# Second self-attention of a six-stage transformer kernel: the softmax's sums and scaling moved behind the value product

**Trace summary.** One profiled execution on the slowest core, in us unless ns is written; L12 is line 12 of the kernel. 1 busy time (PEld: TensorE's weight loads), 2 busy tenths in 40 slices (PEclk: granted clock), 3 DMA queues, 4 the chain that ended last, 5 costly groups with the idle time before them and its releaser, 6 DMA issues.

```text
span 935.6 us, 13472 instructions
## 1 busy us (share of the span) xinstructions
PE 833.7 (89%) x5214; PEld 666.9 (71%) x5214; DVE 626.8 (67%) x1112; ACT 397.6 (42%) x732; POOL 300.2 (32%) x244
## 2 busy tenths in 40 slices
PE   7988255689889999996899999988988999999998
PEld 5555134574568888885788988875667489898988
DVE  6565979849868888864465555638885284939391
ACT  3324523222357777751665554732533450404040
POOL 3021496002442111112565555614500502323210
PEclk8999676788999999998999999998995999999999
DMA  9940000039158999937142333200000401111001
GB/s 343 416 157 1 0 1 1 1 116 421 29 198 317 348 324 340 345 72 250 52 158 113 113 114 114 91 1 26 1 1 7 174 0 47 46 46 46 1 1 46
DMA packets 23585, 114.08 MB, mean 122 GB/s; under 512 B 2497, under 2 KB 9953, under 8 KB 11745
## 3 DMA queue, kind: packets, MB, share of 16 engines
q1 hardware_dynamic: 20450, 109.02, 31.0%
q0 software_dynamic: 3072, 4.20, 2.3%
HBM read 107.97 MB, written 5.24 MB: 121 GB/s over the span
## 4 chain that ended last, share of the span: by engine, by line
PE 71%; DVE 19%; ACT 4%; issue 3%; POOL 2%; DMA 1%; ACTq 0%; DVEq 0%; POOLq 0%
PE bank L132 35%; PE bank L1461 6%; PE bank L1163 3%; DVE arena L894 3%; POOL arena L837 2%; PE bank L549 2%; PE bank L1436 2%; DVE f_hT_hi L1958 2%; PE bank L614 2%; DVE arena L893 2%; PE bank L587 2%; PE bank L1497 2%; PE bank L1507 2%; PE bank L1825 1%; PE bank L273 1%
## 5 line engine op out<-in xcount | busy, mean ns | idle before, releaser
L1263 DVE TENSOR_TENSOR we_lo<-arena,we_hi 128x1024 fp32r<-128x1024 f32 x80 | 96.1, 1219 | 21.5 <-ACT we_hi L1214 21.5
L1919 ACT ACTIVATE arena<-bank,bcol 128x512 f32<-128x512 f32 x64 | 44.0, 689 | 114.4 <-PE bank L132 88.3
L1214 ACT ACTIVATE we_hi<-arena 128x1024 fp32r<-128x1024 f32 x80 | 80.8, 1055 | 0.0
L132 PE MATMUL bank<-f_w_lo,f_hT_hi 128*128 128x256 f32 x256 | 72.4, 283 | 0.0
L132 PE MATMUL bank<-f_w_hi,f_hT_hi 128*128 128x256 f32 x256 | 72.4, 283 | 0.0
L132 PE MATMUL bank<-f_w_hi,f_hT_lo 128*128 128x256 f32 x256 | 72.3, 283 | 0.0
L1810 POOL CAST f_w_hi<-arena 128x2048 fp32r<-128x2048 f32 x8 | 16.0, 1995 | 171.1 <-DMA arena<-in_f_w 60.3
L1388 POOL DMA_INDIRECT acc_rows<-w_even,arena x16 | 26.6, 1664 | 126.8 <-DMA acc_rows<-w_even,arena 98.8
L273 PE MATMUL bank<-const 128*128 128x256 f32 x160 | 41.7, 424 | 25.7 <-DVE arena L894 21.0
L1461 PE MATMUL bank<-arena 128*128 128x257 f32 x256 | 62.5, 387 | 1.0 <-DVE arena L1667 0.9
L1960 DVE TENSOR_TENSOR f_hT_lo<-arena,f_hT_hi 128x512 fp32r<-128x512 f32 x64 | 57.2, 894 | 2.2
(11 more groups left out here) (277 smaller groups left out, 2303.9 us busy)
## 6 DMA issues: line engine op xcount, KB each, us to landing
arena<-in_ctxT SPq DMA_DIRECT2D x16, 1028.0 KB, 8.6
arena<-in_ctx SPq DMA_DIRECT2D x16, 1024.0 KB
arena<-in_we_g SPq DMA_DIRECT2D x16, 1024.0 KB, 8.1
arena<-in_we_u SPq DMA_DIRECT2D x16, 1024.0 KB, 10.6
arena<-in_we_d SPq DMA_DIRECT2D x16, 1024.0 KB, 5.8
arena<-in_f_w SPq DMA_DIRECT2D x8, 1024.0 KB, 4.9
arena<-in_ctx_last SPq DMA_DIRECT2D x8, 512.0 KB
w_odd<-in_w SPq DMA_DIRECT2D x1, 2048.0 KB, 21.3
```

Of the source, the lines that this page charges most:

```text
L132: r = pe.matmul(o, lhsT[i][at_l], rhs[j][at_r], start=(start and n == 0), stop=(stop and n == 2))
L1214: act.activation(we_part(we_hi[e % 2], i), we_part(we[e % 3], i), ACT.Copy).then_inc(c_whi, 1)
L1263: dve.tensor_tensor(we_part(we_lo[e % 3], i), we_part(we[e % 3], i), we_part(we_hi[e % 2], i).bitcast(F32), ALU.subtract).then_inc(c_wlo, 1)
L1919: act.activation(f_tmp[c % 2], bank[c % 4][:, :], ACT.Gelu, bias=bcol[:, K_BE1 + e * 8 + m:K_BE1 + e * 8 + m + 1]).then_inc(f_gel, 1)
```

**Timings so far.**

| | before |
| --- | --- |
| time, median of 3 runs | 934.69 us (934.13 to 938.02) |
| profiled execution: its time, and its span | 937.44 us, 935.6 us |
| mean granted TensorE clock, of full speed | 0.938 |
| busy over the span: TensorE, VectorE, ScalarE, GpSimd | 89%, 67%, 42%, 32% |
| 661 to 674 us: TensorE, VectorE busy, clock | 13.00 us, 11.30 us, 1.00 |
| 674 to 691 us: TensorE, VectorE busy, clock | 16.70 us, 15.57 us, 1.00 |
| 691 to 707 us: TensorE, VectorE busy, clock | 10.55 us, 11.53 us, 0.79 |
| 707 to 721 us: TensorE, VectorE busy, clock | 13.76 us, 4.26 us, 0.51 |
| sum of a row of probabilities (L948), scaling of one (L950), VectorE, 8 of each | 682 ns, 692 ns |
| copy of a value product out of bank 6 (L693), ScalarE, 8 | 382 ns |

**Computes.**

```python
def _L1_attn_ref(x, Wq, Wk, Wv, Wo):
    ...
    B, N, D = x.shape                       # 32, 32, 256
    H = NUM_HEADS                           # 16
    d_k = D // H                            # 16
    ...
    Q, K, V = (proj(Wq), proj(Wk), proj(Wv))
    cos, sin = _rope_tables(N, d_k, x.dtype)
    Q = _apply_rope(Q, cos, sin)
    K = _apply_rope(K, cos, sin)
    scores = jnp.einsum('bhnd,bhmd->bhnm', Q, K) / jnp.sqrt(jnp.asarray(d_k, x.dtype))
    causal = jnp.tril(jnp.ones((N, N), dtype=bool))
    scores = jnp.where(causal, scores, -jnp.inf)
    attn = jax.nn.softmax(scores, axis=-1)
    out = jnp.einsum('bhnm,bhmd->bhnd', attn, V)
    out = out.transpose(0, 2, 1, 3).reshape(B, N, D)
    return jnp.einsum('oi,bni->bno', Wo, out)
...
x = x + _L1_attn_ref(_layernorm(x, axis=-1), L1_attn_Wq, L1_attn_Wk, L1_attn_Wv, L1_attn_Wo)
x = x + _L1_ffn_ref(_layernorm(x, axis=-1), ...)
```

**Modification.** The exponentials go to TensorE as they are. For each group, four products of the turned probabilities with a matrix of ones (`head_ones`, 128 x 64, one block of 16 columns for each head of four) put each head's row sums into bank 7, one copy in each of the head's 16 channels. VectorE inverts these 128 x 256 sums and multiplies the value product by them on its way from bank 6 to `yT`, which ScalarE did by a plain copy before. `normalize` is gone, and so is the `exp` semaphore; the queues of VectorE and ScalarE are ordered anew.

```diff
--- before.py
+++ after.py
@@ -521,8 +521,11 @@
         SELF_SEMS = ("proj", "k_out", "q_out", "v", "v_out", "vx", "kx_act", "kx_dve", "s",
                      "lowered", "probs", "turn", "turned", "av", "y", "out", "added")
         self_sems = {k: {s: sem(f"{n}_{s}") for s in SELF_SEMS + more}
-                     for k, n, more in ((1, "b", ("s_out", "sorted", "carried", "flagged")), (4, "e", ("rope", "exp")))}
+                     for k, n, more in ((1, "b", ("s_out", "sorted", "carried", "flagged")), (4, "e", ("rope", "summed")))}
         stat = small[:, 0:G * H]
+        SUM_BANK = 7
+        head_ones = small[:, 192:192 + QH * HD]
+        head_sums = small[:, 256:256 + D]
         bq_scaled = small[:, 128:128 + DT]
         stat_b = stat[:, :, None].broadcast_to([P, G * H, L])
 
@@ -607,6 +610,12 @@
                     pe.wait_ge(q["vx"], g // 4 + 4)
                 if g >= 1:
                     pe.wait_ge(q["y"], g)
+                if k == 4:
+                    for m in range(NQ):
+                        r, kk = (m % 2) * 64, m // 2
+                        i = pe.matmul(bank[SUM_BANK][r:r + 64, kk * P:kk * P + P], head_ones,
+                                      pT[g % 2][:, m, :], start=True, stop=True)
+                    i.then_inc(q["summed"], 1)
                 for b in range(BG):
                     for m in range(NQ):
                         r, kk = (m % 2) * 64, m // 2
@@ -799,21 +808,16 @@
             def exps(g):
 
                 act.wait_ge(q["lowered"], g + 1)
-                act.activation(S[:, g, :], S[:, g, :], ACT.Exp, scale=HD ** -0.5).then_inc(q["exp"], 1)
+                act.activation(S[:, g, :], S[:, g, :], ACT.Exp, scale=HD ** -0.5).then_inc(q["probs"], 1)
 
             for g in range(4):
                 exps(g)
             keys_queries(1)
-            act_attend(act, q, 0, 4)
+            for g in range(4):
+                act_turned(act, q, g)
             act.wait_ge(q["rope"], 12)
             act_spread_keys(act, q, 0, 1)
-            for g in range(4, G + 3):
-                if g < G:
-                    exps(g)
-                if 4 <= g - 2 < G:
-                    act_turned(act, q, g - 2)
-                if 4 <= g - 3:
-                    act_values_out(act, q, g - 3)
+            staggered(4, lambda g: exps(4 + g), lambda g: act_turned(act, q, 4 + g))
 
         def pool_self(pool, k):
             q = self_sems[k]
@@ -941,31 +945,35 @@
                 dve.tensor_tensor(S_rows[:, r, :], logits, stat_b[:, r, :],
                                   ALU.subtract).then_inc(q["lowered"], 1)
 
-            def normalize(g):
-
-                r = slice(g * H, g * H + H)
-                dve.wait_ge(q["exp"], g + 1)
-                link(dve, dve.tensor_reduce(stat[:, r], S_rows[:, r, :], AX_X, ALU.add))
-                link(dve, dve.reciprocal(stat[:, r], stat[:, r]))
-                dve.tensor_tensor(S_rows[:, r, :], S_rows[:, r, :], stat_b[:, r, :], ALU.mult).then_inc(q["probs"], 1)
-
+            def values_out(g):
+
+                dve.wait_ge(q["summed"], g + 1)
+                link(dve, dve.reciprocal(head_sums, bank[SUM_BANK][:, 0:D]))
+                dve.wait_ge(q["av"], g + 1)
+                dve.tensor_tensor(yT[:, :, g * P:g * P + P], bank[6][:, 0:D].rearrange("p (k t) -> p k t", k=DT),
+                                  head_sums.rearrange("p (k t) -> p k t", k=DT), ALU.mult).then_inc(q["y"], 1)
+
+            dve.tensor_copy(head_ones.rearrange("p (h d) -> p h d", d=HD),
+                            const[:, C_BATCH:C_BATCH + QH, None].broadcast_to([P, QH, HD]))
             rope(kT, "k_out", 0)
             rope(qT, "q_out", 0)
             dve_spread_keys(dve, q, 1, 0)
             for g in range(4):
                 lower(g)
-            for g in range(4):
-                normalize(g)
             rope(kT, "k_out", 1)
             for g in range(2):
-                dve_residual(dve, 4, g)
+                values_out(g)
+                if g:
+                    dve_residual(dve, 4, g - 1)
             rope(qT, "q_out", 1)
+            for g in range(2, 4):
+                values_out(g)
+                dve_residual(dve, 4, g - 1)
             dve_spread_keys(dve, q, 1, 1)
-            for g in range(2, 4):
-                dve_residual(dve, 4, g)
-            staggered(4, lambda g: lower(4 + g), lambda g: normalize(4 + g))
+            dve_residual(dve, 4, 3)
             for g in range(4, G):
-                dve_residual(dve, 4, g)
+                lower(g)
+            staggered(4, lambda g: values_out(4 + g), lambda g: dve_residual(dve, 4, 4 + g))
 
         def w_b(j):
             return w_odd[:, j * DT * D:(j + 1) * DT * D].rearrange("p (k n) -> p k n", k=DT)
```

**Outcome.** The kernel now needs 1.9% more time.

| | before | after |
| --- | --- | --- |
| time, median | 935.05 us (934.13 to 938.02, 4 runs) | 953.58 us (953.43 to 953.96, 4 runs) |
| ratio, 95% interval | 1 | 1.0193 (1.017 to 1.0216) |
| profiled execution: its time, and its span | 937.44 us, 935.6 us | 953.43 us, 951.6 us |
| mean granted TensorE clock | 0.938 | 0.935 |

The kernel is slower by 1.9%, 18.5 us in the medians. The profiled execution of before was 2.4 us above its median, so the two traces differ by 16.0 us. Three marks on TensorE place them: the first turning of probabilities (the first L600 before, L603 after), the first product of the second half's scores, and the first product of the next stage (L1825, now L1833).

A forecast was written before the change was run, and what follows sets the result against it. It took the stage as bound by VectorE's queue until about 706 us, then by TensorE at half its clock. 934.7 + 11 (scores' delay) + 8 (ring) - 2 (shorter last step) gave about 952 us, 8 times in 10 between 942 and 962.

The forecast's parts named there:

- 17 us on the stage: New work's stage: 11 us delay of the second half's scores, plus 8, less 2 for a shorter last step.
- The inversion's price: VectorE, 128x256 sums: 7 ns a column, so an estimated 1.9 us each; eight inversions and scalings make 18.7 us.
- The delay of the scores: Second half's scores: 9 to 13 us later, as VectorE passes rotary blocks and inversion-scaling pairs before spreading the keys.
- The ring: Second half: residual queued ahead of next inversion, 5.8 us a group, about 7.9 at low clock; three turns add 5 to 11.
- 8 less 2 for the end: Second half: 8 us added in the sum for the three turns, 2 us taken off for a shorter last step.
- The low clock: Second half: TensorE idles about 3 us each turn and falls to the lower clock level, a turn taking about 7.9 us.
- The filler: Between the halves: TensorE starts its 7.07 us of filler only after the first half's last projection, ahead of the scores.

**Why the prediction was right, and where its terms were off.**

The prediction was 952 us; measured were 953.58 us, 1.9% slower than before. It said that the new inversions are dear and stand badly in VectorE's queue in both halves, and that holds. How near the sum came is in part luck: its terms put 17 us on the stage, the two traces show 15.1 us there, and the medians differ by 18.5 us.

**The main cause.** In the second half VectorE's queue held the addition of a group's projection to x ahead of the next group's inversion. The addition waits for the projection, which TensorE makes after the next group's values, and those values' scaling waits for the inversion. So these steps ran one after the other: a turn, from one group's scaling to the next's, took 6.3, 5.7 and 9.3 us (712.77, 719.08, 724.76, 734.10 us; the last one also has the 1.4 us scaling of the next layernorm in it). With only that addition moved behind the next scaling, a turn took about 3.1 to 3.4 us, the second half 26.95 us instead of 39.83, and the ratio to the kernel before fell from 1.0193 to 1.003. Against the kernel before, the second half cost only 5.3 us of the loss and the first 9.8; the order counts as the main cause because changing it alone gave back the most. The idea itself is not slow: with the first half left as before and the addition moved, the kernel took 928.6 us, 0.76% faster than before (ratio 0.9924, 0.9901 to 0.9946).

**The second cause.** Ahead of the second half's scores 9.8 us were lost. Putting only the first half back brought this stretch from 27.91 to the 18.13 us of before, and the kernel to 944.57 us. The old sums and scalings stood where VectorE had to wait for the projected keys anyway. The kernel before began the rotary block of the second half's keys here:

```profile
674.32 0.73 DVE L923 STREAM_SHUFFLE z<-arena 128x512 f32<-128x512 f32 x1
```

That is 0.98 us behind the first turning. With the old sums and scalings gone it began 2.60 us ahead of it, only 3.6 us earlier, though they had taken 6.4 us. The new inversions and scalings, four times 2.1 us, stand behind that wait, between the rotary blocks and ahead of the spreading of the keys, and VectorE waited for TensorE's products 1.6 us more between them. VectorE was done with that half 6.7 us later (25.11 us after the first turning instead of 18.41), and the scores started another 3.1 us after that, behind TensorE's filler, which was queued behind the last projection of the half. The inversion's price is the smaller part of the 9.8 us: with a copy in its place 3.2 us went and 6.6 us stayed.

**The inversion's price.** It was put at 1.9 us from 7 ns a column between 4 and 16 columns; it took 1.75, which is 6.25 ns a column from 16 to 256 ((1754 - 253) / 240). The term was 8% too large. That it would be far above an ordinary 128x256 operation was right: a copy of the same sums took 0.42 us, and with the copy in its place the stage was 10.35 us shorter. The Trainium skill, in "VectorE: DVE Perf Modes", section "First, the fixed hardware budget", says that `Reciprocal` is an iterative divide with a repeat count of 8. In time, the rows show a smaller factor: an ordinary operation took 421 ns at 256 columns and 692 at 512, so it grew by (692 - 421) / 256 = 1.06 ns a column, and a column of the inversion cost 5.9 times that.

**The delay of the scores.** The delay of the second half's first scores was put at 9 to 13 us, with 11 in the sum; measured were 9.8. The prediction named the rotary blocks, the inversions and the filler, but gave no sum for them, and it did not say that of the 6.4 us of old work which leave VectorE there only 3.6 would count. After TensorE's 5.20 us gap the low clock came in this half too, which the prediction did not have: the last ones-products, values and projections took 1.12, 1.89 and 2.68 us, where 0.66, 1.10 and 1.99 are full speed.

**The ring.** A turn (ones-products, values, projection, addition, inversion, scaling) was put at 5.8 us at full clock and 7.9 at half, adding 5 to 11 us in three turns. The turns summed to 21.3 us, between 3 x 5.8 and 3 x 7.9, and the second half cost 5.3 us more than before, where 8 less 2 for the end had been put. The low clock was expected in all turns and came only in the last: 0.99 over 716 to 725 us with TensorE busy for 3.02 us of 9, and 0.50 from 725 to 737. What pulled the three turns to the middle of the estimate was the last one with the layernorm's scaling in it, which the sum had left out. So two misses of this term offset each other.

**The filler.** The 16 products whose result nobody uses, ahead of the second half's scores, were counted as a pure delay. Taken out, the scores started 3.1 us earlier in the stage, but the second half took 5.5 us longer, because the first two groups' scores and the later turns ran at 1.2 GHz (granted clock 0.56 from 716 to 725 us): 954.88 us, no gain. The Trainium skill, in "TensorE: Matmul & The Clock Gate", section "What's actually happening", says that a throttled clock is the default and that activity releases it; the trace agrees, with scores at 1.96 us a group after the gap and 1.09 after two groups of work.

**What the prediction did not see.** It priced the ring but not what its removal was worth. For the moved addition 5 to 8 us were expected, with turns of 3.8 us; 12.9 us left the second half, with turns of 3.1 to 3.4 us. The layernorm's scaling came behind the last turn, and the clock stayed at 1.00 (over the 22.4 us from the first scores) where the kernel before had 0.66 from 691 to 721 us.

**What stays open.** The traces of before and after differ by 16.0 us and the medians by 18.5. The execution of before that was profiled was 2.4 us slower than its median; no trace shows in which stage. The changed kernel was not run again beside the experiments, so its ratio, not its time, was set beside theirs. The kernel that is 0.76% faster than before also subtracts the maxima of all four groups of the second half before anything else, where the kernel before interleaved that with its normalizing; how much of the gain is this order and how much the new sums was not separated.

**What to carry to other kernels.**

Before work is moved behind a matrix product, look at whether it stood in a wait: VectorE's sums and scalings of the first half filled the wait for the projected keys, and their replacement did not. In an engine's queue, do not put an operation that waits for the far end of a chain (here the residual) ahead of the one that starts the next turn of it; swapping the two was worth 12.9 us of a 39.8 us stretch. And count an inversion by its columns: broadcasting the sums over 16 channels before inverting them turned 16 columns (0.25 us) into 256 (1.75 us).

**What the runs showed of the hardware.**

- The inversion on VectorE cost 6.25 ns a column in f32, between 16 columns read from SBUF and 256 read from a PSUM bank, against 1.06 ns a column of an ordinary operation. What the source's place does to this was not separated.
- The same work and the same idle time of TensorE did and did not lower its clock. The changed kernel and the one with only the addition of the second half moved have the same first half. In both, TensorE was busy for 3.20 of the 5.10 us from the first turning on, at a granted clock of 1.00, and the second ones-products came after an idle of 1.60 us. In the changed kernel the values behind them took 1.10 us, full speed. In the other they took 1.82:

```profile
677.79 0.66 PE L616 MATMUL bank<-arena,small 128*64 128x128 f32 x8 [1.60 <-DVE arena L953]
678.25 1.82 PE L623 MATMUL bank<-arena 128*64 128x32 f32 x32
```

- Longer gaps went both ways too. In the changed kernel a gap of 3.25 us was followed by full speed (values 1.10 us, projection 1.13); with only the first half put back, a gap of 3.24 us was followed by values at 1.13 us and then a projection at half speed (2.08 us); in the kernel before, a gap of 2.75 us was followed by turning at half speed (1.12 us, where 0.66 is full speed). So the length of a gap alone did not say whether the clock would fall.
